# Another order of the work on five engines at the front of the second attention

### What is the reference?

```python
def _L0_ffn_ref(x, w1, b1, gamma, beta, w2, b2):
    h = bitlinear(x, w1, b1)
    h = jax.nn.gelu(h, approximate=False)
    h = layernorm(h, gamma, beta)
    return bitlinear(h, w2, b2)
...
def _L1_attn_ref(hidden_states, ...):
    qr = _rmsnorm(hidden_states @ q_a_w.T, q_a_ln_w)
    q = (qr @ q_b_w.T).reshape(b, s, H, NOPE + ROPE)
    ckv = hidden_states @ kv_a_w.T
    c_kv, k_pe = (ckv[..., :KVR], ckv[..., KVR:])
    k_pe = _rope(k_pe[:, :, None, :], cos, sin)
    kv = (_rmsnorm(c_kv, kv_a_ln_w) @ kv_b_w.T).reshape(b, s, H, NOPE + VDIM)
    iq = (qr @ idx_wq_b_w.T).reshape(b, s, IH, ID)
    ik = _layernorm(hidden_states @ idx_wk_w.T, idx_kn_w, idx_kn_b)
    iw = hidden_states @ idx_wproj_w.T * IH ** (-0.5)
    ...
x = x + _L0_attn_ref(_L0_cond_ref(x, ...), ...)
x = x + _L0_ffn_ref(_L0_cond2_ref(x, ...), ...)
x = x + _L1_attn_ref(_L1_cond_ref(x, ...), ...)
x = x + _L1_ffn_ref(_L1_cond2_ref(x, ...), ...)
```

### Which lines change?

It moves calls; no operation is added, removed or resized, and no wait inside a function is changed. In TensorE's own loop the next tile's `front_turn_y` and the finished tile's `front_turn_out` come ahead of `front_project`; in the last rounds of the feed-forward loop `front_turn_y(0)` to `(2)` and `front_project(0)` and `(1)` come earlier (`front_project(1)` ahead of the last long row's `turn_row`). ScalarE's and VectorE's orders follow: in VectorE's loop `front_rotary` now stands behind `front_y` and ahead of `front_lower`, `front_key` and `front_statistics`. GpSimd takes the inverse root of tile 0 ahead of its last `x_plus_bias`.

```diff
@@ -603,11 +603,18 @@
                 ch.step(gp.tensor_tensor(hb[t % 4][:, :], hb[t % 4][:, :], gamb[:, :], ALU.mult))
                 gp.tensor_tensor(hb[t % 4][:, :], hb[t % 4][:, :], betb[:, :], ALU.add).then_inc(e_beta, 1)
 
+            def front_root(t):
+
+                gp.wait_ge(f_bn, t + 1)
+                gp.tensor_tensor(fs[t % 4][:, 7:10], fs[t % 4][:, 4:7], half[:, 0:3], ALU.pow).then_inc(f_rstd, 1)
+
             for i in range(NT + 2):
                 if 0 <= i - 1 < NT:
                     affine(i - 1)
                 if i < NT:
                     inverse_root(i)
+                if i == NT + 1:
+                    front_root(0)
                 if 0 <= i - 2 < NT:
                     x_plus_bias(i - 2)
             gp.sem_inc(phase, 1)
@@ -618,8 +625,8 @@
                                  pattern=[[-1, T]], channel_multiplier=1).then_inc(i_init, 1)
 
             for t in range(NT):
-                gp.wait_ge(f_bn, t + 1)
-                gp.tensor_tensor(fs[t % 4][:, 7:10], fs[t % 4][:, 4:7], half[:, 0:3], ALU.pow).then_inc(f_rstd, 1)
+                if t:
+                    front_root(t)
                 if t == 1:
                     gp.wait_ge(s_hw, 8)
                     ch.did(gp.memset(causb[:, :, :], 0.0))
@@ -1015,6 +1022,9 @@
                 if i < NT:
                     quantise(i)
                     diagonal(i)
+                if i == NT:
+                    front_tanh(2)
+                    front_upper(0)
                 if 0 <= i - 1 < NT:
                     normed(i - 1)
                 if i < NT:
@@ -1023,39 +1033,35 @@
                     act.wait_ge(in_f, 16 * 6)
                     act.activation(wfhi[:, :, :], wfst[:, :, :], ACT.Copy).then_inc(f_w, 1)
                 if i == NT + 1:
+                    front_upper(1)
+                    front_tanh(3)
                     front_squares(0)
-                    front_copies(0)
+                    front_upper(2)
                 if 0 <= i - 2 < NT:
                     quantise_row(i - 2)
                 if i < NT:
                     gelu(i)
-                if i == NT:
-                    front_tanh(2)
-                    front_upper(0)
+                if i == NT - 1:
+                    front_tanh(0)
+                    front_tanh(1)
                 for h in range(2):
                     if 0 <= i - 2 < NT:
                         turned_row(i - 2, h)
                 for n in LATENT.get(i, ()):
                     latent_copy(n)
-                if i == NT - 1:
-                    front_tanh(0)
-                    front_tanh(1)
-                if i == NT:
-                    front_tanh(3)
-                    front_upper(1)
             act.sem_inc(phase, 1)
-            for i in range(4, NT + 6):
-                if 1 <= i - 4 < NT:
-                    front_squares(i - 4)
-                    front_copies(i - 4)
-                if 0 <= i - 6 < NT:
-                    front_turned(i - 6)
-                if 0 <= i - 4 < NT:
-                    front_scaled(i - 4)
+            for i in range(1, NT + 3):
+                if 2 <= i and i + 1 < NT:
+                    front_upper(i + 1)
+                if 0 <= i - 3 < NT:
+                    front_turned(i - 3)
+                if i + 3 < NT:
+                    front_tanh(i + 3)
+                if 0 <= i - 1 < NT:
+                    front_copies(i - 1)
+                    front_scaled(i - 1)
                 if i < NT:
-                    front_tanh(i)
-                if 0 <= i - 2 < NT:
-                    front_upper(i - 2)
+                    front_squares(i)
 
             def split_q(n, x):
 
@@ -1576,7 +1582,14 @@
                     first_scale(i)
                 if 0 <= i - 2 < NT:
                     statistics(i - 2)
+                    if i == NT + 1:
+                        front_lower(0)
                     mean_part(i - 2)
+                if i == NT + 2:
+                    dve.wait_ge(in_f, 16 * 6)
+                    front_lower(1)
+                    front_statistics(0)
+                    front_variances(0)
                 if 0 <= i - 3 < NT:
                     row_scale(i - 3)
                 if 0 <= i - 4 < NT:
@@ -1588,29 +1601,23 @@
                     front_y(1)
                 if i == NT + 1:
                     front_y(2)
-                    front_lower(0)
-                if i == NT + 2:
-                    dve.wait_ge(in_f, 16 * 6)
-                    front_statistics(0)
-                    front_lower(1)
-                    front_variances(0)
             dve.sem_inc(phase, 1)
-            for i in range(3, NT + 5):
+            for i in range(1, NT + 3):
+                if i + 2 < NT:
+                    front_y(i + 2)
+                if 0 <= i - 2 < NT:
+                    front_rotary(i - 2)
+                if i + 1 < NT:
+                    front_lower(i + 1)
+                if 0 <= i - 1 < NT:
+                    front_key(i - 1)
                 if i < NT:
-                    front_y(i)
+                    front_statistics(i)
                 if 0 <= i - 3 < NT:
-                    front_key(i - 3)
-                if 0 <= i - 2 < NT:
-                    front_statistics(i - 2)
-                if 0 <= i - 1 < NT:
-                    front_lower(i - 1)
-                if 0 <= i - 5 < NT:
-                    front_qr_lower(i - 5)
-                if 0 <= i - 2 < NT:
-                    front_variances(i - 2)
-                if 0 <= i - 3 < NT:
-                    front_rotary(i - 3)
-                if i == 3:
+                    front_qr_lower(i - 3)
+                if i < NT:
+                    front_variances(i)
+                if i == 1:
                     add_down(NT - 1)
             barrier(dve, 3)
             dve.sem_inc(i_acc, 6)
@@ -2052,29 +2059,32 @@
                 last.then_inc(f_t, 1)
 
             for i in range(NT + 3):
+                if i == NT:
+                    front_turn_y(0)
+                if i == NT + 1:
+                    front_turn_y(1)
+                    front_project(0)
                 if 0 <= i - 3 < NT:
                     down_row(i - 3)
                 if i < NT:
                     turn_y(i)
                     up(i)
                 if i == NT + 1:
-                    front_project(0)
-                    front_turn_y(1)
+                    front_turn_y(2)
+                    front_project(1)
                 for h in range(2):
                     if 0 <= i - 2 < NT:
                         turn_row(i - 2, h)
                 for n in LATENT.get(i, ()):
                     latent_products(n)
-                if i == NT:
-                    front_turn_y(0)
             pe.sem_inc(phase, 1)
             for i in range(2, NT + 3):
-                if 0 <= i - 1 < NT:
-                    front_project(i - 1)
-                if i < NT:
-                    front_turn_y(i)
+                if i + 1 < NT:
+                    front_turn_y(i + 1)
                 if 0 <= i - 3 < NT:
                     front_turn_out(i - 3)
+                if i < NT:
+                    front_project(i)
             barrier(pe, 3)
             def q_products(bank, x, w):
 
```

### What does the profiler show before the change?

The page is one execution under the profiler, slowest core; times in us unless marked ns, Lnnn a source line. Parts: engine busy times, 40 slices in busy tenths (PEclk is TensorE's granted clock), DMA queues, the critical chain, the costliest instruction groups (busy, mean ns, idle before and its releaser), DMA issues.

```text
span 1035.6 us, 14053 instructions
## 1 busy us (share of the span) xinstructions
PE 891.5 (86%) x4440; PEld 656.7 (63%) x4440; DVE 696.0 (67%) x1544; ACT 567.0 (55%) x1443; POOL 460.0 (44%) x398
## 2 busy tenths in 40 slices
PE   4889799998899899999779666999714999999897
PEld 2557677886788678877535454656403767676586
DVE  7784986688767777422577455888497666666554
ACT  3334455555564556566668453333256676767653
POOL 0105555464644645330067425999531545454000
PEclk9999999999999899999999776999755999999999
DMA  6101000100001000030220002000020000000000
GB/s 218 31 0 36 16 26 16 46 16 26 16 18 44 1 26 16 30 129 1 100 117 2 0 32 72 24 21 18 3 78 15 6 7 6 6 7 1 1 8 33
DMA packets 15935, 32.87 MB, mean 32 GB/s; under 512 B 5888, under 2 KB 9216, under 8 KB 14848
## 3 DMA queue, kind: packets, MB, share of 16 engines
q1 hardware_dynamic: 15872, 32.08, 9.1%
HBM read 31.03 MB, written 1.05 MB: 31 GB/s over the span
## 4 chain that ended last, share of the span: by engine, by line
PE 57%; DVE 19%; POOL 8%; ACT 7%; issue 7%; DVEq 1%; ACTq 1%; POOLq 0%; DMA 0%; SPq 0%
PE ps L1800 9%; PE ps L2143 4%; PE ps L1830 4%; POOL ish L670 4%; PE ps L1793 4%; PE ps L1815 4%; PE ps L1857 4%; PE ps L2178 3%; PE ps L2232 3%; PE ps L2151 2%; PE ps L1834 2%; PE ps L1873 2%; PE ps L2035 2%; PE ps L1844 2%; DVE df L1261 2%
## 5 line engine op out<-in xcount | busy, mean ns | idle before, releaser
L1800 PE MATMUL ps<-yhi,whi 128*128 128x512 f32 x192 | 87.9, 458 | 13.6 <-DVEq L1279 7.2
L1800 PE MATMUL ps<-yhi,wlo 128*128 128x512 f32 x192 | 76.8, 400 | 0.0
L1800 PE MATMUL ps<-ylo,whi 128*128 128x512 f32 x192 | 76.7, 399 | 0.0
L1137 ACT ACTIVATE p<-ps,negm 128x128 f32<-128x128 f32 (+1 forms) x128 | 52.9, 424 | 40.2 <-DVE negm L1690 40.2
L707 POOL TENSOR_TENSOR ish<-ish,tabs 128x512 f32<-128x512 f32 x28 | 35.6, 1271 | 87.8 <-DVE ish L1709 87.8
L541 POOL TENSOR_TENSOR rshq<-rshq,tabqs 128x512 f32<-128x512 f32 x16 | 20.5, 1281 | 116.3 <-DVE rshq L1278 116.3
L512 POOL TENSOR_TENSOR nf<-nf,nb 128x256 f32<-128x256 f32 x24 | 22.9, 954 | 106.8 <-DVE db L1235 106.8
L1690 DVE TENSOR_REDUCE negm<-ps 128x1 f32<-128x128 f32 (+1 forms) x128 | 39.7, 352 | 42.8 <-PE ps L2145 42.8
L1092 ACT ACTIVATE ps<-ps 128x384 f32<-128x384 f32 x64 | 25.6, 422 | 67.8 <-PE ps L2106 67.8
L1815 PE MATMUL ps<-wo,ot 128*128 128x256 f32 x256 | 60.7, 380 | 0.7 <-ACT ot L797 0.7
L792 ACT ACTIVATE pta<-ps 128x512 f32<-128x512 f32 x32 | 19.1, 598 | 72.2 <-PE ps L1844 72.1
(11 more groups left out here) (334 smaller groups left out, 2854.7 us busy)
## 6 DMA issues: line engine op xcount, KB each, us to landing
wst<-in_wset SPq DMA_DIRECT2D x16, 384.0 KB, 2.9
hw<-in_hw SPq DMA_DIRECT2D x1, 4608.0 KB, 14.6
ust<-in_w SPq DMA_DIRECT2D x3, 1024.0 KB, 5.0
wvst<-in_wv SPq DMA_DIRECT2D x4, 512.0 KB, 3.8
wo<-in_wo SPq DMA_DIRECT2D x8, 256.0 KB, 2.6
wtern<-in_w SPq DMA_DIRECT2D x2, 1024.0 KB, 5.8
wi<-in_wi SPq DMA_DIRECT2D x16, 128.0 KB, 2.0
kt<-in_kt SPq DMA_DIRECT2D x4, 256.0 KB, 4.6
```

The lines of the kernel that those rows point to most:

```text
L1137: act.activation(p1[h][:, cols], score_bank[h][:, cols], ACT.Exp, bias=negm1[h][:, q:q + 1], accum_out=sums1[h][:, q:q + 1]).then_inc(a_ex ...
L1800: last = pe.matmul(out_[:, :], wt[x][:, c, mt * P:(mt + 1) * P], yt[:, c, w * HALF:(w + 1) * HALF], start=(m == 0), stop=(m == 5))
```

### How fast was the old version?

| | |
|---|---|
| time, median of 3 runs | 1039.13 us (1037.33 to 1041.29) |
| profiled execution, own time | 1037.35 us |
| its span | 1035.6 us |
| PE busy | 891.5 us, 86% |
| DVE busy | 696.0 us, 67% |
| ACT busy | 567.0 us, 55% |
| POOL busy | 460.0 us, 44% |

### What was expected?

The prediction took chains crossing engines, not one busy engine, to bound the kernel around the change. Start of the front 1.5, steady tiles 1.3 and tail 0.2 sum to 3.0 us saved: 1036.0 us, range 1031.0 to 1040.0.

### Faster or slower?

The kernel now needs 0.99% less time.

The changed kernel takes 1028.6 us (median of 4 runs, 1027.74 to 1031.21), the kernel before 1039.36 us beside it: a ratio of 0.9901, with a 95% interval of 0.9875 to 0.9927. The profiled execution of the changed kernel took 1028.92 us, its span is 1027.1 us; PE is busy for 887.5 us of it, DVE for 699.5, ACT for 568.1, POOL for 460.2, almost as before. The lines of the changed program lie 6 or 7 further down: `quantise_row` is L964 (was L957), `front_squares` L993 (L986), `front_project` L2042 (L2035).

The account below looks back on a forecast made before the run.

Parts of the forecast that it names:

- The step on what bounds the front: Front: chains crossing engines bind, not one busy engine; TensorE projects a tile, then waits for VectorE's rotary step to free the buffer.
- two main terms: Start of the front, 1.5 us from an earlier projection 2, and steady tiles, 1.3 us from TensorE's shorter waits.
- the clock: TensorE in the front: denser work may win the faster level (projection 1.79 us, not 3.11) for a tile or two; not counted.
- The first term: Start of the front: last row quantised about 2 us earlier, its turn beginning about where it did, projection 2 starting 1.5 us earlier.
- The second term: Steady tiles: 0.3 us less TensorE wait for each of four or five tiles, 1.3 us in all.
- The step that failed: Steady tiles: 0.35 us upper-part wait and 0.42 us lower part leave the chain before the rotary step; 0.42 us gated row enters.
- The third term: Tail of the front: a gain of 0.2 us.
- The rival: Last row's turn on TensorE: two projections ahead delay its chain by one slow projection, 3.1 us, for 1042.2 us; slower given 0.07.

### Why was the prediction wrong?

The step on what bounds the front was right: TensorE stands idle in a chain over the other engines, and it is order, not work, that the change alters. The forecast of 3.0 us fell short because its two main terms were too small and the clock was left at zero; the measured gain is 10.8 us, and the two profiles differ by 10.6 us between the last long row's up projection and the next stage.

**The main cause.** The new order took about 6 us of waiting out of the chain, twice the forecast; the rest is TensorE's clock. Some 7.5 us of the 10.6 us lie ahead of and between the projections: projection 2 starts 4.8 us earlier counted from the last row's up projection (24.2 us instead of 29.0), and the five gaps between projections 2 to 7 (those of tiles 2 to 7) shrank from 14.3 to 11.6 us. Of these 7.5 us, 0.8 are a down projection that ran 1.03 us instead of 1.87, and 0.6 belong to the turns that stand in the old gaps (these gaps took 13.7 us together where added matmuls kept the clock fast); both are clock, and 6.1 us are left. The other 3.0 us are shorter projections.

This split was tested from three sides. With only the last rounds of the feed-forward loop in the new order, the gaps were 14.29 us and projection 2 started at 23.5 us; with only the loops behind them in the new order, the gaps were 11.64 us and projection 2 started at 29.8 us: each part carries its own wait. With eight unused matmuls in each of five gaps, which kept projections 3 to 7 at 1.8 us in both orders, the new order still led by 6.2 us in the trace and 4.9 us in time (1029.64 against 1034.52 us; 3.7 us when each is counted from the kernel before measured beside it). In these 6.2 us, 2.0 are still clock ahead of the first added matmuls, and against them stand 1.6 us by which the first added matmuls delayed a projection, so here too about 6 us are order. And a second profile of the kernel before repeated its waits to 0.1 us.

**The first term, 1.5 us for the start of the front.** The step was that two projections of up to 3.11 us each, put ahead of the last row's turn, would eat what the earlier quantising gives, so that the turn begins about where it did. It began 2.5 us earlier, counted from the row's up projection (18.87 us instead of 21.41): the quantising itself came 2.5 us earlier, and both projections were done at 588.1 us, before it ended at 588.8, so they held the turn up by nothing. Three things were mis-sized. Projection 0 went ahead of the down projection of the row before, in part into a slot of 1.05 us in which TensorE used to wait for that row's copies, and started 3.7 us earlier. Projection 1 took 1.78 us, not 3.11: it came right behind other work, at the fast clock. And the earlier gated rows, which bring the last row's statistics forward by 0.74 us, had no term at all. The saved slot of projection 1, which the forecast named as the gain, is a small part: with that projection alone put back, projection 2 started 0.8 us later.

**The second term, 1.3 us for the steady tiles.** The mechanism was right, the size was not: 2.7 us. The step that failed took the gated row as entering the chain in every gap. It enters only while there is a row left to gate. The last gap in the changed kernel, VectorE from the statistics of projection 6 to the start of projection 7:

```profile
615.52 0.30 DVE L1542 BATCH_NORM_STATS2 fs<-ps 128x6 f32<-128x128 f32 x1 [2.22 <-PE ps L2042]
...
615.95 0.32 DVE L1575 SCALAR_TENSOR_TENSOR qrlo<-ps,lnw,qrhi 128x128 fp32r<-128x128 f32 x1
...
616.66 0.17 DVE L1549 TENSOR_SCALAR fs<-fs 128x3 f32<-128x3 f32 x1
...
617.26 0.29 DVE L1568 TENSOR_TENSOR keys<-rp 128x128 f32<-128x128 f32 x1
...
617.70 0.39 PE L2042 MATMUL ps<-wfhi,fyhi 128*128 128x336 f32 x1 [1.34 <-DVE keys L1568]
```

From the statistics to the lower part of the queries (`qrlo`) it is 0.43 us. In the kernel before the turn, the upper part and the lower part lay between them, and the same pair stood 1.21 us apart:

```profile
622.27 0.30 DVE L1536 BATCH_NORM_STATS2 fs<-ps 128x6 f32<-128x128 f32 x1 [2.22 <-PE ps L2035]
...
623.48 0.34 DVE L1569 SCALAR_TENSOR_TENSOR qrlo<-ps,lnw,qrhi 128x128 fp32r<-128x128 f32 x1
```

That 0.8 us is the whole gain of the last two gaps (2.2 instead of 3.0 us). With a gated row in the chain the first three gaps became 2.08, 2.55 and 2.55 us (2.48, 2.80 and 3.02 before), and only these are near the 0.3 us that was forecast. The third term, 0.2 us for the tail, came to nothing: 6.89 us from the end of projection 7 to the next stage before, 6.88 after.

**The clock, named and set at zero.** The prediction called the faster level possible and left it out of its sum. Projections 2 to 7 took 13.7 instead of 16.7 us, and the last down projection 1.03 instead of 1.87 us; with the 0.6 us in the gaps that is 4.5 us in the profiled pair, more than the whole forecast. The last down projection in the timeline of the kernel before, then of the changed one:

```profile
591.18 1.87 PE L2006 MATMUL ps<-w2q,hqt 128*128 128x256 bf16 x8 [0.25 <-ACT hqt L964]
```

```profile
590.27 1.03 PE L2013 MATMUL ps<-w2q,hqt 128*128 128x256 bf16 x8 [0.34 <-ACT hqt L971]
```

That the low clock followed TensorE's idle time was shown by matmuls put into the gaps of the old order: projections 3 to 7 went from 13.7 to 8.9 us together, and the time fell by 5.1 us (1039.65 to 1034.52). The Trainium skill has it in "TensorE: Matmul & The Clock Gate", Part 1: "the default state is throttled, and activity releases the throttle"; the run with the added matmuls agrees, at a granted clock of 1.00 from projection 3 on. This part is not bound to one order of the work: the rounds alone had 15.5 us in projections 2 to 7, the loops alone 17.0 us in the one profile of them, and the changed kernel with projection 1 put back 15.2 us. At the same gaps of 11.6 us, then, the six projections took 13.7, 15.2 and 17.0 us. So the times of the parts, 9.2 us for the rounds and 5.5 us for the loops, do not add up to 10.8, though their waits do.

**What stays open.** How much of the 3.0 us of shorter projections the new order gives every time is not shown, since no kernel other than the one before was profiled twice. How much of the median's 10.8 us is luck of the clock behind the front was not tested either; the profiled pair itself differs by 8.4 us (1037.35 and 1028.92), so that 10.8 and 10.6 come so near each other is partly luck. From the last addition of the second attention to the first one of the last feed-forward it took 28.6 to 28.9 us in all four profiles with the changed rounds and in one of the kernel before, and 31.0 us in the three others with the old rounds. Nothing of that stretch was changed.

**The rival, 1042.2 us** by the last row's chain being held up by a slow projection, did not come: TensorE was done with projection 1 at 588.1 us, and the row was quantised until 588.8.

### What carries over to other kernels?

Where a chain over several engines bounds a loop, list for one tile which operation each engine has in the chain, and count each gap by itself: the first and last tiles have fewer operations in the way than the middle ones. Work put into a slot where an engine waits anyway costs nothing behind it as long as it ends within the slot, and on TensorE it can also bring back the fast clock, as the added matmuls did here, so the price of moved matmuls belongs at both levels, and the range has to hold both. And when two halves of a change are tried alone, compare their waits in the trace; the times need not add.

### What did the hardware show that was not expected?

Eight matmuls of 128x128 in each idle gap, whose results nobody reads, gained 5.1 us in the kernel before and nothing in the changed one (1029.64 against 1028.6 us), where the first group, still at the low clock, took 2.85 us and delayed a projection by 1.6 us. And the same program differed by 4.2 us between two profiles while the stretch from the last long row's up projection to the next stage took 66.99 and 66.84 us: 3.8 us of the difference lay behind it, and 2.1 of these at the start of the last feed-forward, which ran at a granted clock of 0.94 in one and 0.88 in the other (columns: stretch, us, busy time of PE, PEld, DVE, ACT, POOL, granted clock, DMA share, GB/s; the kernel before, then its second profile):

```profile
979.90:1007.40 27.50, 26.19 (x144) 22.46 (x145) 16.20 (x27) 15.29 (x23) 0.00 (x0) 0.94 0.00 1
```

```profile
981.95:1011.60 29.65, 28.11 (x144) 23.27 (x145) 16.23 (x27) 15.44 (x23) 0.00 (x0) 0.88 0.00 1
```

A difference of a few microseconds between two single profiles of this kernel is therefore looked up by stretch before it is given to a change.
